# The rails stage: a projection of eight half-block products formed by seven

## The diff under test

Two pairs of rails make a unit, and 16 units are walked. A unit's product is cut into halves in three ways: nodes (two times 625), hidden values (the unit's two pairs) and output columns (two times 512). Its eight half-block products become seven, by a form of Strassen's identity: VectorE forms four float32 sums of hidden blocks (s1 to s4) and four of weight blocks (t1 to t4), seven products are made of blocks and sums, and the seven results are taken into three extra accumulators and the quarters of X, which stand for combinations until GpSimd and VectorE unmix them in the last unit. Five PSUM banks hold a product's five tiles and three the hidden values, which are computed between the tiles of products 1, 4, 5 and 6, in parts of 250, 125 and 250 nodes a block. Weights are scaled by a bound on their sums, from sums of absolute values on ScalarE, and one weight block is loaded a second time. The room for the float32 blocks is found by keeping the transposed x in DRAM: it is stored tile by tile, and each pair's rows are loaded from there. The stage's preparation of the next layer's weights (peaks, and the splitting into hi and lo) lies in the last unit, its splitting at that unit's end.

```diff
-HID_UP = 7
+HID_UP = 5
...
+    UNITS = PAIRS // 2
+    STAGES = 5
+    PIECES = (slice(0, W), slice(W, WN))
+    SOURCE_A = ("a11", "a11", "a21", "a11", "a22", "a11", "a12")
+    SOURCE_W = ("b11", "b22", "b12", "b11", "b11", "b22", "b21")
+    SCALE = (0, 1, 1, 1, 2, 1, 2)
+    BLOCK = {"a11": (0, 0), "a12": (1, 0), "a21": (0, 1), "a22": (1, 1)}
...
+    PARTS = ((0, 0, 2), (2, 4, 5), (0, 2, 4))
...
+        raw = {n: c.sb(f"raw_{n}", [128, HEADS, WN], F32) for n in BLOCK}
...
+        acc = c.sb("acc", [128, 3, HALF_T, BANK], F32)
+        acc1, acc6, acc7 = [acc[0:P, k] for k in range(3)]
...
+        def goal(q, a, b):
+            half, cols = ((None, None), (None, None), (1, 1), (None, None), (1, 0), (0, 1), (0, 0))[q]
+            if half is None:
+                return (acc1, acc7, None, acc6)[q][:, a:b, :]
+            return X[:, half * HALF_T + a:half * HALF_T + b, cols * BANK:(cols + 1) * BANK]
...
+                    sp.dma_start(xt_d[0, :, t], stage[t % STAGES]["hi"].rearrange("p o f -> p (o f)")).then_inc(stored[t % STAGES], 16)
...
+                for k in range(STAGES):
+                    sp.wait_ge(stored[k], 32 * TILES // STAGES)
+                x_load(0, 0, 0)
...
+                    nc.gpsimd.partition_all_reduce(tops[:, TOP[name]:TOP[name] + 1], sums[:, TOP[name]:TOP[name] + 1], 128,
...
+                nc.gpsimd.memset(acc[:], 0.0).then_inc(blank, 1)
...
+                last = 21 * (UNITS - 1) + 3
+                pool.wait_ge(acc_used, last + 3)
+                nc.gpsimd.tensor_tensor(acc6, acc6, acc1, ALU.add).then_inc(pool_added, 1)
+                nc.gpsimd.tensor_tensor(quarter_of(0, 0), quarter_of(0, 0), acc1, ALU.add).then_inc(pool_added, 1)
...
+                pool.wait_ge(acc_used, last + 15)
+                nc.gpsimd.tensor_tensor(quarter_of(1, 0), quarter_of(1, 0), acc7, ALU.add).then_inc(pool_added, 1)
...
+                def w_sum(name, u, spent, free):
...
+                    nc.scalar.activation(junk, b_of[name], ACT.Abs, accum_out=sums[:, k:k + 1]).then_inc(summed, 1)
...
+                def a_hi(u, q, b, piece):
...
+                    act.wait_ge(acc_sum, 5 * n + (5 if piece else 2))
...
+                    nc.scalar.activation(hid[(q + b) % 2]["hi"][:, :, PIECES[piece]], raw[SOURCE_A[q]][:, :, PIECES[piece]], ACT.Copy,
...
+                def w_hi(u, q, b):
...
+                    act.wait_ge(acc_sum, 5 * n + 5)
...
+                    nc.scalar.activation(w[(q + b) % 2]["hi"], b_of[SOURCE_W[q]], ACT.Copy,
...
+                def body(u, b, left):
+                    for q in range(7):
+                        nu, nq, nb = (u, q + 1, b) if q < 6 else (u + 1, 0, 1 - b)
+                        if q < 6 or left >= 1:
+                            a_hi(nu, nq, nb, 0)
+                            a_hi(nu, nq, nb, 1)
+                            w_hi(nu, nq, nb)
...
+                        if q == 0:
+                            w_sum("b21", u, "a12", 14 * u + 2)
...
+                        if left == 0 and q == 6:
+                            next_hi(0, KT)
...
+                def a_lo(u, q, b, piece):
...
+                    nc.vector.scalar_tensor_tensor(part["lo"][:, :, PIECES[piece]], raw[SOURCE_A[q]][:, :, PIECES[piece]],
+                                                   scales["hidden"][:, 0:1], part["hi"][:, :, PIECES[piece]],
+                                                   ALU.mult, ALU.subtract).then_inc(a_lo_set, 1)
...
+                def w_lo(u, q, b):
...
+                    nc.vector.scalar_tensor_tensor(part["lo"], b_of[SOURCE_W[q]], w_scale[:, k:k + 1].bitcast(F32), part["hi"],
+                                                   ALU.mult, ALU.subtract).then_inc(w_lo_set, 1)
...
+                def s3(u):
...
+                    nc.vector.tensor_tensor(raw["a11"][:], raw["a11"][:], raw["a21"][:], ALU.subtract).then_inc(s_set, 1)
...
+                def s1(u):
...
+                    nc.vector.tensor_tensor(raw["a21"][:], raw["a21"][:], raw["a22"][:], ALU.add).then_inc(s_set, 1)
...
+                def s2(u):
...
+                    nc.vector.tensor_tensor(raw["a11"][:], raw["a22"][:], raw["a11"][:], ALU.subtract).then_inc(s_set, 1)
...
+                def s4(u):
...
+                    nc.vector.tensor_tensor(raw["a11"][:], raw["a12"][:], raw["a11"][:], ALU.subtract).then_inc(s_set, 1)
...
+                def t3(u):
...
+                    nc.vector.tensor_tensor(b_of["b22"], b_of["b22"], b_of["b12"], ALU.subtract).then_inc(t_set, 1)
...
+                def t1(u):
...
+                    nc.vector.tensor_tensor(b_of["b12"], b_of["b12"], b_of["b11"], ALU.subtract).then_inc(t_set, 1)
...
+                def t2(u):
...
+                    nc.vector.tensor_tensor(b_of["b11"], b_of["b22"], b_of["b11"], ALU.add).then_inc(t_set, 1)
...
+                def t4(u):
...
+                    nc.vector.tensor_tensor(b_of["b11"], b_of["b21"], b_of["b11"], ALU.subtract).then_inc(t_set, 1)
...
+                def take(u, q, a, b):
+                    n, k = 7 * u + q, SCALE[q]
+                    dve.wait_ge(acc_sum, 5 * n + b + 10)
+                    to = goal(q, a, b)
+                    nc.vector.scalar_tensor_tensor(to, ps[0:P, a:b, :], out_scale[0:P, k:k + 1], to, ALU.mult,
+                                                   ALU.add).then_inc(acc_used, 1)
...
+                scale_of(0, 0)
+                t3(0)
+                a_lo(0, 0, 0, 0)
+                a_lo(0, 0, 0, 1)
+                w_lo(0, 0, 0)
+                s3(0)
+                scale_of(1, 0)
+                dve.wait_ge(blank, 1)
+                def body(u, b, left):
+                    for q in range(7):
+                        nu, nq, nb = (u, q + 1, b) if q < 6 else (u + 1, 0, 1 - b)
+                        more = q < 6 or left >= 1
+                        if more:
+                            a_lo(nu, nq, nb, 0)
+                            a_lo(nu, nq, nb, 1)
...
+                        take(u, q, 0, 2)
+                        if more:
+                            w_lo(nu, nq, nb)
+                        if q == 0:
+                            s1(u)
+                        if q == 1:
+                            s2(u)
+                        if q == 2:
+                            scale_of(2, u)
+                        if q == 3:
+                            s4(u)
+                        if q == 5 and left >= 1:
+                            scale_of(0, u + 1)
+                        if q == 6 and left >= 1:
+                            s3(u + 1)
...
+                        take(u, q, 2, 4)
...
+                        if q == 0:
+                            t1(u)
+                        if q == 1:
+                            t2(u)
+                        if q == 2:
+                            t4(u)
+                        if q == 5 and left >= 1:
+                            t3(u + 1)
+                        if q == 6 and left >= 1:
+                            scale_of(1, u + 1)
...
+                        take(u, q, 4, 5)
...
+                        if left == 0 and q == 6:
+                            dve.wait_ge(acc_used, 21 * u + 24)
+                            parts_of(4, 0)
+                            dve.wait_ge(parts_set, 2 * TILES)
+                            layer_of(0, HALF_T)
+                            next_lo(0, KT)
...
+                def project(u, q, b, t):
+                    n = 7 * u + q
+                    if t == 0:
+                        pe.wait_ge(w_lo_set, n + 1)
+                        pe.wait_ge(a_lo_set, 2 * n + 3)
+                    if t == 2:
+                        pe.wait_ge(a_lo_set, 2 * n + 4)
+                    if t in (0, 2, 4):
+                        pe.wait_ge(acc_used, 3 * n + 1 + t // 2)
+                    for k in range(K4):
+                        for i, (l, r) in enumerate(SPLIT):
+                            mm = nc.tensor.matmul(ps[0:P, t, :], hid[(q + b) % 2][l][:, k, t * P:(t + 1) * P],
+                                                  w[(q + b) % 2][r][:, k, :], start=(k == 0 and i == 0),
+                                                  stop=(k == K4 - 1 and i == 2))
+                    mm.then_inc(acc_sum, 1)
                 for t in range(TILES):
                     turn(t)
                 pe.wait_ge(xt_lo_set, TILES)
+                pe.wait_ge(xs_in[0], 128)
+                for j in range(3):
+                    hidden("a11", j, None, 0)
+                for j in range(3):
+                    hidden("a21", j, ("a11", 0), 0)
+                pe.wait_ge(xs_in[1], 128)
+                for j in range(3):
+                    hidden("a22", j, ("a21", 0), 0)
+                def body(u, b, left):
+                    for q in range(7):
+                        for t in range(HALF_T):
+                            project(u, q, b, t)
+                            if t not in (0, 1, 3):
+                                continue
```

(205 more changed lines are left out.)

335 lines of the change are left out of this document (163 added, 172 removed).

## What the kernel has to compute

```python
xr = x.reshape(b, t, RAILS, RAIL_W)                       # 64 rails of 16
y = jnp.einsum('btri,hrij->bthrj', xr, rail_maker)        # 4 heads
z = jnp.einsum('bthrj,hrkj->bthrk', y, rail_up_proj)      # 64 a rail and head
h = jax.nn.gelu(z.reshape(b, t, -1), approximate=False)   # 16384 a node
out = h @ w_cproj.T                                       # 16384 -> 1024
...
x = x + _L0_ffn_ref(_layernorm(x, axis=-1)[None], L0_ffn_rail_maker, L0_ffn_rail_up_proj, L0_ffn_w_cproj)[0]
x = x + _L1_gnn_ref(_layernorm(x, axis=-1), edge_index, L1_gnn_W, L1_gnn_b)
```

## The kernel as it stood

| | |
|---|---|
| time, median of 3 runs | 2937.23 us (2936.04 to 2938.47) |
| profiled execution: its own time, its span | 2938.83 us, 2937.1 us |
| mean granted TensorE clock of the profiled execution | 0.975 |
| busy share of the span: PE, DVE, ACT, POOL | 95%, 54%, 28%, 4% |
| the rails stage's products of hidden values: first and last start | 603.0 us, 2313.7 us |

### Its profile

The page is one execution under the profiler, slowest core; times in us unless marked ns, Lnnn a source line. Parts: engine busy times, 40 slices in busy tenths (PEclk is TensorE's granted clock), DMA queues, the critical chain, the costliest instruction groups (busy, mean ns, idle before and its releaser), DMA issues. The chain is left out here.

```text
span 2937.1 us, 35177 instructions
## 1 busy us (share of the span) xinstructions
PE 2798.4 (95%) x13070; PEld 1848.2 (63%) x13070; DVE 1596.8 (54%) x2547; ACT 810.5 (28%) x947; POOL 106.9 (4%) x108
## 2 busy tenths in 40 slices
PE   8999299889999999999999999999999899989998
PEld 5555178656666666666666666666666566666676
DVE  6766868765555555555555555555556743222111
ACT  3111276432322322222222223222222221011111
POOL 0000000000000000000000000000000000000121
PEclk9999699889999999999999999999999999999999
DMA  4201300111111111111111111111111001113896
GB/s 149 58 27 34 77 1 1 69 64 44 39 65 35 41 63 35 41 63 35 54 51 37 67 35 41 63 35 41 63 35 64 11 3 21 39 64 118 303 339 202
DMA packets 107969, 192.69 MB, mean 66 GB/s; under 512 B 24395, under 2 KB 71629, under 8 KB 107899
## 3 DMA queue, kind: packets, MB, share of 16 engines
q1 hardware_dynamic: 101462, 176.39, 18.4%
q0 software_dynamic: 4896, 10.25, 1.4%
q10 hardware_dynamic: 1540, 5.12, 0.4%
HBM read 157.47 MB, written 27.40 MB: 63 GB/s over the span
## 5 line engine op out<-in xcount | busy, mean ns | idle before, releaser
L1128 PE MATMUL rails_ps_acc<-rails_w_hi,rails_hid_hi 128*125 128x512 f16 x2560 | 971.1, 379 | 3.0 <-DVE rails_hid_lo L992 3.0
L1128 PE MATMUL rails_ps_acc<-rails_w_lo,rails_hid_hi 128*125 128x512 f16 x2560 | 970.9, 379 | 0.0
L1128 PE MATMUL rails_ps_acc<-rails_w_hi,rails_hid_lo 128*125 128x512 f16 x2560 | 970.8, 379 | 0.0
L1078 DVE SCALAR_TENSOR_TENSOR keep_X<-rails_ps_acc,rails_out_scale,keep_X 125x512 f32<-125x512 f32 x640 | 478.5, 749 | 689.7 <-PE rails_ps_acc L1128 689.7
L901 ACT ACTIVATE rails_act_f<-rails_ps_h,keep_scale_gelu 128x1000 f32<-128x1000 f32 x160 | 175.2, 1095 | 1191.8 <-PE rails_ps_h L1114 1191.8
L1128 PEld LDWEIGHTS rails_ps_acc<-rails_w_hi,rails_hid_lo 128*125 128x125 f16 x2560 | 349.7, 137 | 203.4 <-issue 0.6
L1128 PEld LDWEIGHTS rails_ps_acc<-rails_w_hi,rails_hid_hi 128*125 128x125 f16 x2560 | 349.7, 137 | 195.5 <-issue 3.9
L1128 PEld LDWEIGHTS rails_ps_acc<-rails_w_lo,rails_hid_hi 128*125 128x125 f16 x2560 | 349.7, 137 | 190.8 <-issue 0.4
L992 DVE SCALAR_TENSOR_TENSOR rails_hid_lo<-rails_act_f,keep_scale_hidden,rails_hid_hi 128x1000 f16<-128x1000 f32 x160 | 200.6, 1253 | 49.8 <-ACT rails_hid_hi L909 49.8
L909 ACT ACTIVATE rails_hid_hi<-rails_act_f,keep_scale_hidden 128x1000 f16<-128x1000 f32 x160 | 180.5, 1128 | 31.1 <-ACT rails_act_f L901 29.7
L755 PE MATMUL att_ps_o<-att_zh,counts_room 125*125 125x257 f32 x800 | 175.7, 383 | 6.2 <-DVE counts_room L664 6.2
(11 more groups left out here) (285 smaller groups left out, 2425.3 us busy)
## 6 DMA issues: line engine op xcount, KB each, us to landing
carried_w_land<-cproj SPq DMA_DIRECT2D x32, 2048.0 KB
ffn_w<-W SPq DMA_DIRECT2D x51, 1024.0 KB, 12.4
rails_xs<-rails_xt_hi SPq DMA_DIRECT2D x64, 78.1 KB, 2.1
rails_xs<-rails_xt_lo SPq DMA_DIRECT2D x64, 78.1 KB, 2.1
keep_X<-x SPq DMA_DIRECT2D x10, 448.0 KB
z_d<-open_z SPq DMA_DIRECT2D x10, 448.0 KB
att_zh<-z_d SPq DMA_DIRECT2D x4, 1120.0 KB
xn_d<-ffn_xn SPq DMA_DIRECT2D x10, 448.0 KB
```

Of the source, the lines that this page charges most:

```text
L1078: nc.vector.scalar_tensor_tensor(to, ps_acc[0:P, j, :], out_scale[b][0:P, 0:1], to, ALU.mult, ALU.add).then_inc(acc_used, 1)
L1128: mm = nc.tensor.matmul(ps_acc[0:P, j, :], hid[k2][l][:, k, (j // 2) * P:(j // 2 + 1) * P], w[b][r][:, k, cols], start=(k == 0 and n == 0) ...
```

## On the chip

Faster: a run takes 5.1% less time than it did.

The changed kernel takes 2787.95 us (median of 4 runs, 2785.47 to 2789.61) where the kernel before takes 2936.81 (median of 4 runs): a ratio of 0.9492, 95% interval 0.9475 to 0.9508, 149 us less. The profiled execution spans 2787.8 us.

The account below looks back on a forecast made before the run. The prediction took TensorE, busy for all of a 500 us stretch of the rails loop, as the limit. Its terms: 2937 - 207 + 6 + 8 + 12 + 11 = 2767 us; it predicted 2768, 2745 to 2808 for 8 in 10.

Parts of the forecast that it names:

- The removed matmuls: Rails loop, TensorE: 960 of 7680 projection matmuls removed at 0.216 us each, 207 us less, all on the path setting the end.
- The price of 0.216 us: Rails loop: cost of a 512-wide matmul on TensorE, from 2411 matmuls in a fully busy 500 us stretch.
- The hidden values in 768 matmuls instead of 640: Rails loop, TensorE: hidden values keep their columns but come in more matmuls, 6 us added.
- VectorE has less work than TensorE: Each unit of the rails loop: VectorE's products, sums and scales make 84 us, below TensorE's 95 us.
- The rival: Rails loop: ScalarE's and VectorE's ordered queues wait on each other, 16 us a product, about 3026 us; slower given 0.04.
- The sums: VectorE's block sums in each unit: four hidden sums of 2.8 us and four weight sums of 2.3 us.
- The start: Before the first product: a store to DRAM and its return, and larger first gelu, hi and lo parts, 12 us added.
- The end: Behind the last results: eight weight splittings of about 1.28 us on VectorE, 11 us added.
- The waits of the loop: Rails loop: products 0 and 1 ask VectorE for 13.8 us each against TensorE's 13 to 14; 8 us allowed in all.

## Afterwards

### Why the prediction was right in direction and 20 us short

The forecast was 2768 us, within 2745 to 2808; measured were 2788. The main cause of the gain: TensorE, fully busy in the rails loop, has 960 of 7680 projection matmuls less. With the same share left out of the kernel before and nothing else changed the time fell by 206 us, to 2732. The other 56 us are given back in three places, one of which the forecast had not seen.

- **The removed matmuls: 207 us forecast, 206 measured.** The price of 0.216 us for a matmul of 512 columns, taken from the pace of a full stretch and not from a matmul's 379 ns, was right.
- **The hidden values in 768 matmuls instead of 640: 6 us forecast, about 5 by the trace.** Without the last unit's GpSimd additions the changed kernel's projection lasted 2.3 us longer than that of the kernel before with an eighth of its matmuls left out, though 28 more of the hidden matmuls lie ahead of it (2.3 us by their columns, an estimate at the same pace).
- **VectorE has less work than TensorE: right.** Its rows gave 84 us a unit (16 units of seven products) against TensorE's 95; the trace has 419/500 x 95.2 = 80 against 95.2. The rival, ordered queues that hold every product to 16 us, did not come: a product took 95.2/7 = 13.6. The sums were forecast at 2.8 and 2.3 us and took 2.75 and 2.28. With all 128 of VectorE's block sums and the last unit's six GpSimd additions left out the time was 2759.5 us, with only the additions left out 2759.1.
- **The start: 12 us forecast, 12.6 measured** (first projection matmul at 620.5 us, before at 607.9). The forecast named the trip through DRAM and larger first gelu, hi and lo parts, without a split. The trip is the small part: with it alone put into the kernel before, the tiles stored whole, the time was 2940.7 us beside 2937.3, 3.4 us more. The rest lies behind the first hidden values, from which the first projection is now 14.6 us away and was 4.8: TensorE's queue has the 36 matmuls of three blocks ahead of the first product, and waits for the gelu between them (7.5 us in five waits).
- **The end: 11 us forecast.** TensorE's wait before the next layer grew from 5.9 to 20.6 us. Without VectorE's eight splittings of the next layer's weights there the kernel took 2778.2 us, so they cost 9.8, 1.2 each; the forecast had 1.28:

```profile
2179.26 2.43 DVE L1223 SCALAR_TENSOR_TENSOR carried_w_land<-early_comb_hi,carried_w_up,carried_w_land 128x1024 f16<-128x1024 f32 x2
2181.61 2.47 DVE L1223 SCALAR_TENSOR_TENSOR carried_w_land<-early_comb_lo,carried_w_up,carried_w_land 128x1024 f16<-128x1024 f32 x2
2184.00 4.87 DVE L1223 SCALAR_TENSOR_TENSOR carried_w_land<-rails_raw_a,carried_w_up,carried_w_land 128x1024 f16<-128x1024 f32 x4
2188.90 0.22 DVE L1330 RECIPROCAL keep_rstd<-keep_std 125x10 f32<-125x10 f32 x1
```

VectorE runs them one behind the other, and the reciprocal that the next layer waits for stands in the queue behind them.
- **The waits of the loop: 8 us forecast, 29 measured with the last unit's. This is the step that failed, and the main cause of the 20 us.** The forecast counted VectorE's own instructions and allowed 8 us for a lag that they might build up in products 0 and 1 of a unit. In the 15 units ahead of the last there is next to none: TensorE is busy 498.8 of 500 us. The loss lies in the last unit, in the six additions by which GpSimd unmixes the quarters of X, which the forecast did not price at all. An addition of 125x2560 takes GpSimd 6.5 us and more, and an instruction of VectorE with both operands in SBUF that comes while it runs stands until it has ended: a hidden lo part took 7.12 us in place of 1.8. TensorE then waits for VectorE's lo parts, 12.5 + 6.9 us, and goes on at the lower of its two clock levels, 1.2 GHz, for a while: the granted clock was 0.64 in the 12 us of the longest wait, and behind that wait, as behind one of 4.4 us, the first 14 matmuls took 5.9 to 6.0 us, one every 0.43 us, before they came every 0.216 again; the two together cost 5.9 us. With the six additions left out the kernel took 2759.1 us, 29 less, the lo parts of that unit had their usual length, the waits for them were gone, and the wait before the next layer was 2.2 us shorter. It was not a signal of GpSimd's that VectorE waited for: from 2060 us to the next layer's start VectorE's only wait is one of 0.5 us, for TensorE's queue.

The Trainium skill (SBUF — State Buffer, "Who interferes with whom") states this rule: a VectorE instruction with two SBUF inputs contends with a GpSimd instruction that reads SBUF, and whichever comes second stands until the first has ended; a VectorE instruction with at most one SBUF input, outside the two-port modes, does not contend, and a GpSimd instruction that only writes SBUF does not hold up one with two. The trace agrees in all three: 7.12 us for two SBUF operands; 1.27, as ever, for the adding of two accumulators to their target during an addition, with one operand in PSUM; and beside GpSimd's clearing of the accumulators a weight sum took its 2.28:

```profile
600.84 6.50 POOL L941 MEMSET rails_acc<- 128x7680 f32 x1 [6.17 <-DMA xt_d<-rails_acc]
...
601.62 2.28 DVE L1166 TENSOR_TENSOR carried_w_land<-carried_w_land 128x2048 f32<-128x2048 f32 x1
```

The account: 2732 us with only the matmuls removed; 29 for the additions, 9.8 for the splittings, 12.6 at the start make 2783. Of the last 5, 2.7 are the rest of the end's wait (20.6 - 5.9 = 14.7, less 9.8 for the splittings and 2.2 that went with the additions), and 2.3 are the loop's: with the additions left out its projection ran from 619.0 to 2141.0 us, 1522.0, where the kernel before with an eighth of its matmuls left out took 607.8 to 2127.5, 1519.7. The kernel before itself differed by 1.5 us between the sets of runs, so these last two terms are an account and not shown each by itself. The forecast came within 20 us by the right price of its largest term and by ends that were nearly rightly sized. That its 8 us of waits cover a part of the 29 is luck: they were meant for a lag in the loop that did not come.

What was not tried: the six additions on VectorE. One of the same shape already stands there and takes 2.8 us, but they would lengthen the queue that is the full one in that unit. Nor was the reciprocal tried ahead of the splittings, so what of the 9.8 us an order can win back is not shown.

### What to carry to other kernels

When work is taken off an engine that is busy all the time, price it by the engine's pace over a full stretch, and then look for what is given back at the ends, where nothing runs beside it: here the first 15 units kept nearly the whole gain, and the start, the last unit and the end gave back about a quarter of it. When GpSimd gets elementwise work that reads SBUF beside a full VectorE, count its time as VectorE's wherever VectorE's instructions have both operands in SBUF. And on an ordered queue, what the next stage needs first (here a reciprocal of ten columns) should not stand behind what it needs later.

### What the runs showed of the hardware that was not expected

- GpSimd's addition holds VectorE up until it ends and not by a share: 6.60 and 7.02 us (13.62 for two) for instructions of 1.3 and 1.8.
- It goes the other way too: in nearly every unit one of GpSimd's four spreadings of a weight sum over the partitions is released together with a float32 weight sum on VectorE, and takes 2.3 to 2.4 us in place of 0.35 (17.3 us busy in 500 us of the loop; 7.4 with VectorE's block sums left out, when none took more than 0.39). Nothing waited for it here.
- The pieces of a store matter far more than the trip: twenty stores of 250 KB in pieces of 250 bytes held the first hidden values for 61.3 us, in pieces of 2000 bytes for 9.3. Loads in pieces of 250 bytes, 128 of them, cost nothing in the loop, where they have a pair's time to land: TensorE passed 2412 matmuls in 500 us with them and 2411 without.
